# Attention 1 of an eight-core transformer kernel: the last group's steps in another order, and one copy on another engine

## The chip, the cores and the metric

The kernel runs on the 8 cores of one Trainium2 chip, as one program for all of them. The metric is the device time of one execution in microseconds, that of the slowest core, as the median of three runs. The cores exchange nothing while they run: each loads its own inputs, computes, and writes its own part of the output.

## What is computed

Six layers follow each other on an input of 2 sequences x 1024 tokens x 128 features. The change touches the second one, the causal attention `_L0_attn_ref` with 16 heads of 8 features:

```python
x = x + 0.5 * _L0_ffn_ref(_layernorm(x), ...)     # mixture of experts
x = x + _L0_attn_ref(_layernorm(x), ...)          # the attention of this change
x = x + 0.5 * _L0_ffn_ref(_layernorm(x), ...)
x = x + 0.5 * _L1_ffn_ref(_layernorm(x), ...)
x = x + _L1_attn_ref(_layernorm(x), ...)
x = x + 0.5 * _L1_ffn_ref(_layernorm(x), ...)

Q, K, V = (jnp.einsum('bsd,hkd->bhsk', x, W) for W in (WQ, WK, WV))
scores = jnp.where(causal, jnp.einsum('bhqd,bhkd->bhqk', Q, K) / math.sqrt(8), -jnp.inf)
attn = jnp.einsum('bhqk,bhkv->bhqv', jax.nn.softmax(scores), V)
return jnp.einsum('bhsv,hdv->bsd', attn, WO)
```

## The kernel before

Each core holds one sequence of 1024 tokens and computes the first attention (functions `attn0_tensor`, `attn0_scalar`, `attn0_gpsimd`, `attn0_vector`) for all 16 heads. The heads form 4 groups of 4, and each group has two pairs; `b` numbers the 8 pairs, and `g, hp = divmod(b, 2)` gives a pair's group and its place in it. The causal scores of a head are packed into 9 halves of 512 columns (`NH = 9`, `HALVES`). So the attention has 72 steps (`ITEMS`): step `v` is one half `h` of one pair `b`, in both of its heads.

- TensorE (PE) computes the scores of a step into one of three PSUM slots of 128x1024 (`score`, line 936).
- ScalarE (ACT) takes their exponentials into SBUF (`probs`, line 1095).
- GpSimd (POOL) zeroes the upper triangle where the half holds a diagonal tile, which 8 of the 9 halves do (line 1137).
- TensorE then multiplies them with V and sums over the keys (`values(g, h, parts)`, line 981). One call covers half `h` of all four heads of a group, so it needs the exponentials and masks of both pairs. A call can be cut into two parts of 256 columns each. The sums of a group gather in the fourth PSUM slot, `slots[3]`, banks 6 and 7.

When the nine halves of a group are summed, `keep_sums` copies `slots[3]` to SBUF, on ScalarE (line 1085), and counts `n.o`. `tokens(g)` then transposes the sums on TensorE (line 992), and `divide(g)` on VectorE (DVE) divides by the softmax's denominator (lines 1174, 1175). The first `values` of the next group waits for `n.o`, since it starts the same banks anew. For the last group the work is finer: VectorE copies bank 6 (line 1181) and ScalarE bank 7 (line 1100), `last_tokens` transposes them in two halves (line 1002), and `features` and `output` (lines 1010, 295 to 297) follow.

The maxima that softmax subtracts run ahead of the steps on TensorE and VectorE (lines 961, 967, 1160). For each pair they end with a transpose (line 949), a scaling to `mrow0` (line 1156), and two small DMAs on SP's queue (line 891) that put the row beside `q0`. The first score of each pair waits for them: `if h == 0: pe.wait_ge(n.moved, 32 * (b + 1))`.

The order of all this on each engine is written out by tables. Step `v` was pair `v // 9`, half `v % 9`. `VALUES[v]` lists the value sums that TensorE issues after step `v`'s scores; `SUMS` says after which step ScalarE copies a group's sums, and `PIECES` after which step `tokens` stands:

```python
        SUMS = {28: 0, 46: 1, 61: 2}
        PIECES = {32: 0, 50: 1, 63: 2}
            for v in range(ITEMS):
                probs(v)
                if v in SUMS:
                    keep_sums(SUMS[v])
```

The slots of scores, maxima and token transposes go round in the order of `order0`, three slots deep, so a step's scores wait until the third item before it has been read.

Of the kernel before, what the change touches and what calls it, by code (L numbers as in the profile page):

```python
# [54 lines left out]
GROUPS = 4  # L55
# [53 lines left out]
def build(nc, a):  # L109
    with ExitStack() as ctx:  # L110
# [692 lines left out]
        DIAG = [half_diagonal(h_) for h_ in range(NH)]  # L803

        def masked_before(v):

            b, h = divmod(v, NH)
            return sum(d is not None for d in DIAG) * b + sum(d is not None for d in DIAG[:h])

# [22 lines left out]
        PROJECT = {at_: (1 + i_ // 2, i_ % 2) for i_, at_ in enumerate((0, 4, 8, 12, 16, 20))}  # L832

        EARLY_FILL = range(8, 13)
        VALUES = {}
        for g_ in range(GROUPS):
            for h_ in range(NH):
                at_ = 2 * NH * g_ + (NH + 2 + h_ if g_ == GROUPS - 1 else 12 + 3 * h_ // 2 if g_ == GROUPS - 2
                                     else max(13, 12 + 2 * h_))
                if g_ == GROUPS - 1:  # L840
                    VALUES.setdefault(min(at_, ITEMS), []).append((g_, h_, (0, 1)))
                    continue
                for part_ in (0, 1):
                    i_ = 2 * h_ + part_
                    at_ = 2 * NH * g_ + (12 + 3 * i_ // 4 if g_ == GROUPS - 2 else max(12 + min(i_, 1), 11 + i_))
                    VALUES.setdefault(at_, []).append((g_, h_, (part_,)))
        SUMS = {28: 0, 46: 1, 61: 2}
        PIECES = {32: 0, 50: 1, 63: 2}
        FIRST_DONE = 1 + max(h_ for h_ in range(NH) for seg_ in half_segments(h_) if seg_[1] == 0)
# [43 lines left out]
        def attn0_tensor(pe, n):  # L893
# [28 lines left out]
            def score(v):  # L922

                b, h = divmod(v, NH)
                g, hp = divmod(b, 2)
# [46 lines left out]
            def values(g, h, parts=(0, 1)):  # L972

                v = 2 * NH * g + NH + h
                pe.wait_ge(n.exp, v + 1)
                pe.wait_ge(n.mask, masked_before(v + 1))
                if h == 0:
                    pe.wait_ge(*((n.k, GROUPS) if g == 0 else (n.o, g)))
                for kt, qc, q, c, w_ in [seg for part in parts for seg in value_parts(h)[part]]:
                    for j in range(HG):  # L980
                        m = nc.tensor.matmul(bank[6 + qc][32 * j:32 * j + 32, q:q + w_],  # L981
                                             v0[:, kt, HG * g + j, :], probs_of(g, j // 2, h)[:, j % 2, c:c + w_],
                                             start=kt == 0 and q == 0, stop=h == NH - 1, skip_group_check=True)
                if 1 in parts:
                    m.then_inc(n.pv, 1)
# [48 lines left out]
            for v in range(ITEMS):  # L1034
# [14 lines left out]
                if piece_at(v) is not None:  # L1049
                    tokens(piece_at(v))  # L1050
            for g, h, _ in VALUES[ITEMS]:
                if h == NH - 1:
                    last_tokens(0)
                values(g, h)
            features(0)
# [5 lines left out]
        def attn0_scalar(act, n):  # L1061
# [25 lines left out]
            def probs(v):  # L1087

                b, h = divmod(v, NH)
                g, hp = divmod(b, 2)  # L1090
# [26 lines left out]
            for v in range(ITEMS):  # L1117
                probs(v)
                for k in max_items(v):
                    if k in PROJECT:  # L1120
                        high(*PROJECT[k])
                    if k - 2 in PROJECT:
                        parts(*PROJECT[k - 2])
                if v in SUMS:
                    keep_sums(SUMS[v])
# [4 lines left out]
        def attn0_gpsimd(pool, n):  # L1130

            for v in range(ITEMS):
                b, h = divmod(v, NH)
                if DIAG[h] is not None:
# [5 lines left out]
        def attn0_vector(dve, n):  # L1140
# [69 lines left out]
            for v in range(ITEMS):  # L1210
                for k in max_items(v):
                    maxima(k)
                if piece_at(v) is not None:
                    divide(piece_at(v))
# [1132 lines left out]
```

## Time and profile before

| | us |
|---|---|
| median of 3 runs | 539.84 (539.75 to 540.49) |
| the profiled execution's own time | 539.22 |
| its span on the slowest core, 7 | 537.5 |
| spans of the 8 cores | 530.7 to 537.5 |

The span runs from a core's first to its last instruction; the execution's own time also holds what lies around it. Of the span of core 7, the attention of this change takes from about 137 to 281 us, and the steps that the change moves from about 250 us on. Each core's TensorE has its own granted clock, whose mean over the span is 0.954 to 0.978 of the full 2.4 GHz. Its two levels are 2.4 GHz, shown as 1.00, and 1.2 GHz, shown as 0.50.

### The profile page before, as it was taken

The page shows a single profiled execution, that of the slowest core. Times are in us where ns is not written, and L with a number is a line of the kernel's source. Part 1 is how long each engine was busy: PE and PEld are TensorE (multiplying, and loading weights), DVE is VectorE, ACT ScalarE, POOL GpSimd, SP SyncE. Part 2 cuts the span into 40 slices and gives each one's busy share as a digit, 9 for nine tenths or more (in the row PEclk, how much of TensorE's full clock was granted, in tenths as well). Part 3 has the DMA queues.
Part 4 walks back from the last instruction along what each step waited for, and adds up shares of the span by engine and source line. Part 5 has one row for each costly group of instructions (what it writes and reads, how often), then busy time and mean ns, then how long its engine had stood idle before and what let it go on. Part 6 is the DMA issues. An engine that isn't in the chain of part 4 may idle for free.

```text
span 537.5 us, 11386 instructions; the slowest of 8 cores (530.7 to 537.5 us)
## 1 busy us (share of the span) xinstructions
PE 482.6 (90%) x4518; PEld 309.7 (58%) x4518; DVE 353.5 (66%) x975; ACT 327.1 (61%) x466; POOL 191.2 (36%) x239
## 2 busy tenths in 40 slices
PE   7979999898777999998879999899999986889876
PEld 4657777775322333333346777677848842566745
DVE  5736677677695888974048858763194367988563
ACT  3747768642448677766626978685335326778824
POOL 5365554800001222212200433336944048557400
PEclk9979999999998899989789999999999999899998
DMA  7732221211000000000000111100013004032000
GB/s 168 196 105 80 79 81 62 95 41 40 2 2 0 2 3 2 2 2 3 1 2 1 41 40 40 39 2 12 1 45 64 1 1 117 1 75 47 2 0 11
DMA packets 12246, 20.28 MB, mean 38 GB/s; under 512 B 3225, under 2 KB 6690, under 8 KB 12066
## 3 DMA queue, kind: packets, MB, share of 16 engines
q1 hardware_dynamic: 12194, 19.55, 13.0%
q8 instruction: 36, 0.59, 0.4%
q14 instruction: 16, 0.13, 0.1%
HBM read 12.04 MB, written 4.33 MB: 30 GB/s over the span
## 4 chain that ended last, share of the span: by engine, by line
PE 66%; DVE 15%; ACT 9%; issue 4%; SPq 3%; DMA 2%; POOL 1%; ACTq 0%; DVEq 0%
PE psum L536 15%; PE psum L295 9%; PE psum L297 8%; PE psum L296 8%; PE psum L981 6%; DVE mx L1951 3%; ACT arena L1095 3%; PE psum L961 3%; PE psum L936 3%; PE psum L344 2%; DVE mx L1160 2%; DVE x L612 2%; PE psum L967 2%; DMA arena<-in_W 1%; DVE miss L1320 1%
## 5 line engine op out<-in xcount | busy, mean ns | idle before, releaser
L576 ACT ACTIVATE arena<-psum,b 128x1024 f32<-128x1024 f32 (+1 forms) x80 | 82.5, 1040 | 36.9 <-PE psum L297 36.3
L1160 DVE TENSOR_REDUCE mx<-psum 128x8 f32<-128x1024 f32 x72 | 85.0, 1218 | 15.5 <-PE psum L961 10.2
L454 POOL TENSOR_TENSOR arena<-arena 128x512 f16<-128x512 f32 x48 | 54.6, 1158 | 101.4 <-ACT arena L463 101.4
L1095 ACT ACTIVATE arena<-psum 128x1024 f32<-128x1024 f32 x72 | 72.5, 1026 | 28.6 <-PE psum L936 27.5
L536 PE MATMUL psum<-ws,arena 128*128 128x128 f32 x640 | 79.5, 278 | 4.0 <-DVE x L612 4.0
L536 PEld LDWEIGHTS psum<-ws,arena 128*128 128x128 f32 x640 | 76.5, 192 | 8.8 <-issue 5.9
L1137 POOL TENSOR_SCALAR_AFFINE_SELECT arena<-arena 128x256 f32<-128x256 f32 x64 | 26.0, 406 | 138.7 <-ACT arena L1095 138.7
L612 DVE SCALAR_TENSOR_TENSOR x<-psum,gw,x 128x128 f32<-128x128 f32 x144 | 39.1, 342 | 31.3 <-PE psum L536 22.9
L295 PE MATMUL psum<-uH,ws 128*128 128x512 f16 x128 | 49.0, 383 | 0.5 <-ACT arena L576 0.5
L297 PE MATMUL psum<-uL,ws 128*128 128x512 f16 x128 | 49.0, 383 | 0.0
L296 PE MATMUL psum<-uH,ws 128*128 128x512 f16 x128 | 49.0, 383 | 0.0
L981 PE MATMUL psum<-arena 128*32 128x256 f32 (+1 forms) x704 | 45.8, 369 | 0.0
L344 PE MATMUL psum<-identb 128*128 128x512 bf16 x140 | 35.5, 413 | 3.0 <-POOL maskt L2149 3.0
L295 PE MATMUL psum<-ws,arena 128*128 128x128 f16 x192 | 34.5, 223 | 2.9 <-POOL arena L454 2.9
L961 PE MATMUL psum<-arena 32*128 32x128 f16 (+2 forms) x336 | 28.2, 266 | 8.5 <-ACT arena L1095 5.1
L297 PE MATMUL psum<-ws,arena 128*128 128x128 f16 x192 | 34.5, 223 | 0.0
L296 PE MATMUL psum<-ws,arena 128*128 128x128 f16 x192 | 34.5, 223 | 0.0
L368 ACT ACTIVATE uH<-psum 128x512 f16<-128x512 f32 (+1 forms) x11 | 6.4, 580 | 42.3 <-PE psum L353 42.3
L1296 DVE TENSOR_TENSOR below<-psum,rank 128x4 f32<-128x4 f32 x31 | 5.0, 161 | 40.3 <-PE psum L1362 40.3
L1283 ACT ACTIVATE miss<-m2a,edge 128x512 f16<-128x512 uint16 x32 | 22.8, 712 | 14.3 <-DVE edge L1318 14.2
L936 PE MATMUL psum<-arena 32*128 32x512 f16 (+3 forms) x192 | 29.4, 349 | 1.6 <-DVE mx L1160 1.0
L1283 ACT ACTIVATE miss<-key_in,edge 128x512 f16<-128x512 uint16 x32 | 22.7, 711 | 11.2 <-DVE edge L1318 11.1
(325 smaller groups left out, 1104.6 us busy)
## 6 DMA issues: line engine op xcount, KB each, us to landing
kept<-ws SPq DMA_DIRECT2D x8, 512.0 KB, 2.9
ws<-kept SPq DMA_DIRECT2D x8, 512.0 KB, 3.3
arena<-arena SPq DMA_DIRECT2D x24, 128.0 KB, 2.3
arena<-in_W SPq DMA_DIRECT2D x6, 384.0 KB, 6.5
arena<-in_PJ SPq DMA_DIRECT2D x2, 512.0 KB, 5.8
ws<-in_W SPq DMA_DIRECT2D x6, 128.0 KB, 6.4
x<-in_x SPq DMA_DIRECT2D x2, 256.0 KB, 3.6
arena<-in_W SPq DMA_DIRECT2D x2, 256.0 KB, 3.6
```

The costliest lines, as they stand in the source:

```text
L295: pe.matmul(out, lH, rH, start=start, stop=False, skip_group_check=skip)
L296: pe.matmul(out, lL, rH, start=False, stop=False, skip_group_check=skip)
L297: return pe.matmul(out, lH, rL, start=False, stop=stop, skip_group_check=skip)
L344: nc.tensor.matmul(bank[1], identb[:, :], identb[:, :].unsqueeze(1).to_broadcast([P, TPC, P]), start=True, stop=True)
L454: nc.gpsimd.tensor_tensor(fL[:, i % 2, r], fh[:, n % HB, r], fH[:, i % 2, r], ALU.subtract).then_inc(f.lo, 1)
L536: m = nc.tensor.matmul(b[:, t * D:(t + 1) * D], fh[:, n % HB, r], wo[:, w], start=first, stop=past, skip_group_check=True)
L576: nc.scalar.activation(dst, pre, func, bias=bias).then_inc(f.act, 1)
L612: m = nc.vector.scalar_tensor_tensor(out=xs[:, tt, :], in0=out_bank(e, c, tk)[:, t * D:(t + 1) * D], scalar=gw[:, e, tt:tt + 1], in1=xs[:, ...
L936: m = nc.tensor.matmul(o_[:, at:at + w_], k0[r, g, kt * P:(kt + 1) * P], q0[r, g, q:q + w_], start=True, stop=True)
L981: m = nc.tensor.matmul(bank[6 + qc][32 * j:32 * j + 32, q:q + w_], v0[:, kt, HG * g + j, :], probs_of(g, j // 2, h)[:, j % 2, c:c + w_], s ...
L1095: nc.scalar.activation(probs_of(g, hp, h).rearrange("p j n -> p (j n)"), slot0("s", v), ACT.Exp, scale=float(DH0) ** -0.5).then_inc(n.exp, 1)
L1160: nc.vector.reduce_max(mx0[:, b % 2, :, at:at + 3 * step + 1:step], o_.rearrange("p (j s n) -> p j s n", j=2, n=P), AX_X).then_inc(n.mxd, 1)
```

## The change

Step `v` is looked up in a new table, `UNIT0`. For pairs 0 to 5 nothing changes. The last two pairs, 6 and 7, now run five halves of pair 6 (steps 54 to 58), five halves of pair 7 (steps 59 to 63), and then halves 5 to 8 of both in turn (steps 64 to 71). `STEP0` is the way back from pair and half to the step. The value sums of the last group (number 3) are issued in parts from step 61 on, instead of as whole halves from step 65 on, and those of half 7 stand ahead of the end of the loop instead of after it. The last value sums of group 2 stand up to one step earlier. Its copy is made by VectorE after step 59 instead of by ScalarE after step 61, and its `tokens` stands after step 61 instead of 63.

```diff
+        UNIT0 = [(b_, h_) for b_ in range(PAIRS - 2) for h_ in range(NH)]
+        UNIT0 += [(PAIRS - 2, h_) for h_ in range(5)] + [(PAIRS - 1, h_) for h_ in range(5)]
+        UNIT0 += [(PAIRS - 2 + hp_, h_) for h_ in range(5, NH) for hp_ in range(2)]
+        STEP0 = {unit: v_ for v_, unit in enumerate(UNIT0)}
...
+        SUMS_AT = (28, 46, 59)
+        SUMS = {at_: g_ for g_, at_ in enumerate(SUMS_AT)}
+        PIECES = {32: 0, 50: 1, 61: 2}
...
-                at_ = 2 * NH * g_ + (NH + 2 + h_ if g_ == GROUPS - 1 else 12 + 3 * h_ // 2 if g_ == GROUPS - 2
-                                     else max(13, 12 + 2 * h_))
-                if g_ == GROUPS - 1:
-                    VALUES.setdefault(min(at_, ITEMS), []).append((g_, h_, (0, 1)))
-                    continue
                 for part_ in (0, 1):
                     i_ = 2 * h_ + part_
-                    at_ = 2 * NH * g_ + (12 + 3 * i_ // 4 if g_ == GROUPS - 2 else max(12 + min(i_, 1), 11 + i_))
+                    at_ = 2 * NH * g_ + (min(12 + 3 * i_ // 4, 15 + i_ // 2) if g_ == GROUPS - 2
+                                         else max(12 + min(i_, 1), 11 + i_))
+                    if g_ == GROUPS - 1:
+                        at_ = min(ITEMS, max(STEP0[PAIRS - 1, h_] + 2, SUMS_AT[GROUPS - 2] + 2 + 2 * i_ // 3))
                     VALUES.setdefault(at_, []).append((g_, h_, (part_,)))
-        SUMS = {28: 0, 46: 1, 61: 2}
-        PIECES = {32: 0, 50: 1, 63: 2}
...
-                b, h = divmod(v, NH)
+                b, h = UNIT0[v]
...
-                if v in SUMS:
+                if v in SUMS and SUMS[v] < GROUPS - 2:
                     keep_sums(SUMS[v])
...
             for v in range(ITEMS):
                 for k in max_items(v):
                     maxima(k)
+                if SUMS.get(v) == GROUPS - 2:
+                    dve.wait_ge(n.pv, NH * (GROUPS - 1))
+                    nc.vector.tensor_copy(o0[:, GROUPS - 2, :], slots[3]).then_inc(n.o, 1)
```

TensorE around the copy. Before, from the scores of step 62 to the last group's first value sums (L936 scores, L992 `tokens`, L981 value sums; `t0_o` counts copies of sums):

```order
L936 MATMUL psum<-arena 128x512 [waits t0_exp]
L936 MATMUL psum<-arena 128x512
L936 MATMUL psum<-arena 128x512 [waits t0_moved,t0_exp]
L936 MATMUL psum<-arena 128x512
L992 MATMUL psum<-ident,arena 128x128 [waits t0_exp,t0_o]
L992 MATMUL psum<-ident,arena 128x128 x7
L936 MATMUL psum<-arena 128x512 [waits t0_exp]
L936 MATMUL psum<-arena 128x512
L936 MATMUL psum<-arena 128x512 [waits t0_exp]
L936 MATMUL psum<-arena 128x512
L981 MATMUL psum<-arena 32x256 [waits t0_o,t0_mask,t0_exp]
L981 MATMUL psum<-arena 32x256 x7
```

After, from the scores of step 60 on (the lines are 939, 995 and 984 now):

```order
L939 MATMUL psum<-arena 128x512 [waits t0_exp]
L939 MATMUL psum<-arena 128x512
L939 MATMUL psum<-arena 128x512 [waits t0_exp]
L939 MATMUL psum<-arena 128x512
L984 MATMUL psum<-arena 32x256 [waits t0_o,t0_mask,t0_exp]
L984 MATMUL psum<-arena 32x256 x3
L984 MATMUL psum<-arena 32x256 [waits t0_mask,t0_exp]
L984 MATMUL psum<-arena 32x256 x3
L995 MATMUL psum<-ident,arena 128x128 [waits t0_exp,t0_o]
L995 MATMUL psum<-ident,arena 128x128 x7
L939 MATMUL psum<-arena 128x384 [waits t0_exp]
L939 MATMUL psum<-arena 128x384
```

The first value sums of the last group stand ahead of `tokens` now, and both still wait for the copy; three steps' scores stood between the third group's last sums and `tokens`, and two stand ahead of the waiting sums now.

TensorE at the end of the steps. Before, from the scores of step 71 (L1002 is `last_tokens`):

```order
L936 MATMUL psum<-arena 128x512 [waits t0_exp]
L936 MATMUL psum<-arena 128x512
L981 MATMUL psum<-arena 32x128 [waits t0_mask,t0_exp]
L981 MATMUL psum<-arena 32x128 x7
L981 MATMUL psum<-arena 32x256 x4
L981 MATMUL psum<-arena 32x128 [waits t0_mask,t0_exp]
L981 MATMUL psum<-arena 32x128 x7
L981 MATMUL psum<-arena 32x256 x4
L1002 MATMUL psum<-ident,arena 128x128 [waits t0_exp,t0_last]
L1002 MATMUL psum<-ident,arena 128x128 x3
L981 MATMUL psum<-arena 32x256 [waits t0_mask,t0_exp]
L981 MATMUL psum<-arena 32x256 x7
```

After, again from the scores of step 71 (line 1005 is `last_tokens`):

```order
L939 MATMUL psum<-arena 128x512 [waits t0_exp]
L939 MATMUL psum<-arena 128x512
L984 MATMUL psum<-arena 32x128 [waits t0_mask,t0_exp]
L984 MATMUL psum<-arena 32x128 x7
L984 MATMUL psum<-arena 32x256 [waits t0_mask,t0_exp]
L984 MATMUL psum<-arena 32x256 x3
L1005 MATMUL psum<-ident,arena 128x128 [waits t0_exp,t0_last]
L1005 MATMUL psum<-ident,arena 128x128 x3
L984 MATMUL psum<-arena 32x256 [waits t0_mask,t0_exp]
L984 MATMUL psum<-arena 32x256 x3
L984 MATMUL psum<-arena 32x256 [waits t0_mask,t0_exp]
L984 MATMUL psum<-arena 32x256 x3
```

Behind the last scores stood the value sums of halves 6, 7 and 8, and now stand those of halves 7 and 8.

VectorE behind the last maxima. Before (L1174 and L1175 are `divide`, L1181 the copy of bank 6):

```order
L1160 TENSOR_REDUCE mx<-psum 128x2x4 [waits t0_mxs] x6
L1166 TENSOR_REDUCE mxr<-mx 128x16 [waits t0_mxs,t0_mxd]
L1156 TENSOR_SCALAR mrow<-psum 16x128 [waits t0_moved,t0_mxs]
L1174 RECIPROCAL r<-psum 128x8x4 [waits t0_mxs]
L1175 TENSOR_TENSOR z<-psum,r 128x8x32 [waits chain]
L1181 COPY arena<-psum 128x512 [waits t0_pv]
```

After:

```order
L1163 TENSOR_REDUCE mx<-psum 128x2x4 [waits t0_mxs] x6
L1169 TENSOR_REDUCE mxr<-mx 128x16 [waits t0_mxs,t0_mxd]
L1159 TENSOR_SCALAR mrow<-psum 16x128 [waits t0_moved,t0_mxs]
L1218 COPY arena<-psum 128x1024 [waits t0_pv]
L1177 RECIPROCAL r<-psum 128x8x4 [waits t0_mxs]
L1178 TENSOR_TENSOR z<-psum,r 128x8x32 [waits chain]
L1184 COPY arena<-psum 128x512 [waits t0_pv]
```

One copy of 128x1024 is added ahead of `divide`; ScalarE loses one of the same size behind the exponentials of step 61.

## Rows read from the trace of the kernel before

**Rows 1.** The page: the span
```profile
span 537.5 us, 11386 instructions; the slowest of 8 cores (530.7 to 537.5 us)
```

**Rows 2.** Spans of cores 4 and 7, from the view of all cores
```profile
core 4: 537.0 us, clock 0.959
...
core 7: 537.5 us, clock 0.965
```

**Rows 3.** Timeline of PE, core 7: start, length, line, count [idle before]
```profile
249.82 0.39 PE L936 MATMUL psum<-arena 32*128 32x384 f16 x4
250.15 1.08 PE L981 MATMUL psum<-arena 128*32 128x128 f32 x24
...
252.37 0.64 PE L981 MATMUL psum<-arena 128*32 128x256 f32 x8
...
256.75 1.09 PE L992 MATMUL psum<-ident,arena 128*128 128x128 f32 x8 [1.80 <-ACT arena L1085]
...
258.58 0.61 PE L936 MATMUL psum<-arena 32*128 32x512 f16 x2 [0.42 <-ACT arena L1095]
259.12 1.93 PE L981 MATMUL psum<-arena 128*32 128x256 f32 x16
...
263.93 1.58 PE L981 MATMUL psum<-arena 128*32 128x256 f32 x24
...
271.62 0.66 PE L1002 MATMUL psum<-ident,arena 128*128 128x128 f32 x4
272.21 1.07 PE L981 MATMUL psum<-arena 128*32 128x256 f32 x16
```

**Rows 4.** Timeline of ACT, core 7, same columns
```profile
250.32 1.02 ACT L1095 ACTIVATE arena<-psum 128x1024 f32<-128x1024 f32 x1 [1.00 <-PE psum L936]
...
254.75 1.02 ACT L1095 ACTIVATE arena<-psum 128x1024 f32<-128x1024 f32 x1 [0.26 <-PE psum L936]
255.68 1.02 ACT L1085 ACTIVATE arena<-psum 128x1024 f32<-128x1024 f32 x1
256.58 3.78 ACT L1095 ACTIVATE arena<-psum 128x1024 f32<-128x1024 f32 x4
...
273.40 0.60 ACT L1100 ACTIVATE arena<-psum 128x512 f32<-128x512 f32 x1 [2.47 <-PE psum L981]
```

**Rows 5.** Windows, core 7, then core 4: PEclk is third from the end
```profile
258.00:265.00 7.00, 6.58 (x55) 2.13 (x56) 0.66 (x2) 4.29 (x5) 1.30 (x4) 0.51 0.00 0
...
257.00:262.00 5.00, 4.59 (x36) 2.40 (x40) 0.78 (x2) 4.13 (x5) 1.00 (x3) 0.66 0.00 0
```

**Rows 6.** Core 4: timeline of PE; line 1002's instructions
```profile
257.41 1.75 PE L992 MATMUL psum<-ident,arena 128*128 128x128 f32 x8 [1.80 <-ACT arena L1085]
...
L1002 PE MATMUL psum<-ident,arena x8: 272/273/328, 270.4 to 273.2; 128*128 128x128 f32 x8
```

**Rows 7.** DVE's 128x1024 copy from PSUM, line 1144
```profile
L1144 DVE CAST arena<-psum x1: 1223/1223/1223, 137.4 to 137.4; 128x1024 f16<-128x1024 f32 x1
```

**Rows 8.** Timeline of POOL, core 7: a mask
```profile
251.41 0.41 POOL L1137 TENSOR_SCALAR_AFFINE_SELECT arena<-arena 128x256 f32<-128x256 f32 x1 [1.61 <-ACT arena L1095]
```

**Rows 9.** SP's queue; DMA traffic of 249.6 to 253.6, 40 slices; the page's landing
```profile
249.67 1.31 SPq L891 DMA_DIRECT2D arena<-mrow  x2
...
GB/s 0 0 0 0 0 0 0 0 0 0 0 0 0 10 8 3 0 0 164 0 10 8 0 0 0 0 0 3 0 0 0 0 0 0 0 0 0 0 0 0
...
ws<-kept SPq DMA_DIRECT2D x8, 512.0 KB, 3.3
```

**Rows 10.** Core 0: two waits of PE, and windows behind them
```profile
226.98 0.39 PE L961 MATMUL psum<-arena 32*128 32x128 f16 x4 [0.92 <-ACT arena L1095]
...
242.43 0.27 PE L949 MATMUL psum<-ident,mxr 128*16 128x128 f32 x1 [0.86 <-DVE mxr L1166]
...
227.00:231.00 4.00, 4.00 (x33) 1.16 (x35) 1.59 (x3) 1.87 (x2) 0.96 (x3) 0.57 0.01 2
242.00:250.00 8.00, 5.89 (x93) 2.46 (x93) 0.56 (x2) 6.45 (x8) 2.44 (x6) 1.00 0.01 3
```

More of the change, by code:

```diff
@@ L803, in build @@
         DIAG = [half_diagonal(h_) for h_ in range(NH)]
+        UNIT0 = [(b_, h_) for b_ in range(PAIRS - 2) for h_ in range(NH)]
+        UNIT0 += [(PAIRS - 2, h_) for h_ in range(5)] + [(PAIRS - 1, h_) for h_ in range(5)]
+        UNIT0 += [(PAIRS - 2 + hp_, h_) for h_ in range(5, NH) for hp_ in range(2)]
+        STEP0 = {unit: v_ for v_, unit in enumerate(UNIT0)}
         def masked_before(v):
-            b, h = divmod(v, NH)
-            return sum(d is not None for d in DIAG) * b + sum(d is not None for d in DIAG[:h])
+            return sum(DIAG[h_] is not None for _, h_ in UNIT0[:v])
         PITCH = 9
@@ L922, in score @@
             def score(v):
-                b, h = divmod(v, NH)
+                b, h = UNIT0[v]
                 g, hp = divmod(b, 2)
@@ L972, in values @@
             def values(g, h, parts=(0, 1)):
-                v = 2 * NH * g + NH + h
+                v = STEP0[2 * g + 1, h]
                 pe.wait_ge(n.exp, v + 1)
                 pe.wait_ge(n.mask, masked_before(v + 1))
-                if h == 0:
+                if h == 0 and parts[0] == 0:
                     pe.wait_ge(*((n.k, GROUPS) if g == 0 else (n.o, g)))
@@ L1050, in attn0_tensor @@
                     tokens(piece_at(v))
-            for g, h, _ in VALUES[ITEMS]:
-                if h == NH - 1:
+            for g, h, parts in VALUES[ITEMS]:
+                if h == NH - 1 and parts[0] == 0:
                     last_tokens(0)
-                values(g, h)
+                values(g, h, parts)
             features(0)
@@ L1087, in probs @@
             def probs(v):
-                b, h = divmod(v, NH)
+                b, h = UNIT0[v]
                 g, hp = divmod(b, 2)
@@ L1132, in attn0_gpsimd @@
             for v in range(ITEMS):
-                b, h = divmod(v, NH)
+                b, h = UNIT0[v]
                 if DIAG[h] is not None:
```

## The prediction

> **What bounds the kernel now.** I read the page first. The span is 537.5 us on core 7 [rows 1], and the spans of all cores say which ones can set the result: core 7, and core 4 only 0.5 us behind it [rows 2]. The cores exchange nothing, so the result is the span of whichever is slowest afterwards. A gain that only core 7 gets ends at core 4.
>
> Then the timeline of PE, in the stretch that the change moves [rows 3]. PE is back to back there, but for two waits: 1.80 us ahead of `tokens` at 256.75 and 0.42 us ahead of step 65's scores at 258.58. The timeline of ACT gives the first wait's cause [rows 4]: the copy of the third group's sums (line 1085) starts at 255.68, because it stands behind the exponentials of step 61, which start at 254.75. It ends at 256.70, and PE starts 0.05 us later.
>
> The windows show the second cost [rows 5]. From 258 to 265 us core 7's granted clock is 0.51, against 1.00 for nearly all of this attention. Of these 7 us, 2 x (1 - 0.51) x 7 = 6.9 us are at 1.2 GHz. Core 4 has 2 x (1 - 0.66) x 5 = 3.4 us of it from 257 to 262. All eight cores have such a spell right behind the 1.80 us wait, of one of these two lengths. Cores 1, 4 and 5 have the short one.
>
> **What the clock costs.** PE's lengths overlap the next one's start by 0.07 us, so at the full clock a step's scores cost 0.32 us, a half's value sums over four heads 1.01 (1.08 in the row), and a part of them 0.57 (0.64) [rows 3]. On core 7 the value sums of half 0 (259.12), of half 1 behind it, and of half 2 (263.93) last 1.93, 1.94 and 1.58 instead of 1.08, and three steps' scores 0.61 instead of 0.39: 0.85 + 0.86 + 0.50 + 3 x 0.22 = 2.9 us. For core 4 I take the time from `tokens` to `last_tokens`: 257.41 to 270.4, 13.0 us [rows 6], where core 7 needs 256.75 to 271.62, 14.9 [rows 3]. Without its spell core 7 would need 14.9 - 2.9 = 12.0, so core 4's spell costs 1.0 us.
>
> The Trainium skill, "TensorE: Matmul & The Clock Gate", section Terms, puts the penalty at the throttled time times (1 - K/N), which is half of it here. By that the spells cost 3.4 and 1.7 us, and both cores would gain 0.5 to 0.7 us more than below if they lost them. PE waits during a part of both spells, so I go by the rows.
>
> **The change, step by step, on core 7.** I follow PE from step 57's scores at 249.82 [rows 3], at the full clock.
> - Value sums of group 2's half 6: as now, to 251.15. Step 58 to 251.47. Half 7 now undivided, 1.01, to 252.48. Step 59 to 252.80, half 8 to 253.81.
> - Step 59 is now the first of pair 7, so it waits for the two DMAs of that pair, which step 63 did before. They are issued from 249.67 to 250.98 [rows 9]. The traffic comes in the slices of 0.1 us up to 251.8, so the rows should be there 0.7 us ahead of step 59 at 252.48. Cost 0, with that cover. SP's queue holds nothing else that anyone waits for here.
> - The copy. PE's last sums to ACT's copy took 0.19 us at the end (272.21 + 1.01 to 273.40) [rows 3, 4]. VectorE has been idle since the last maxima, so its copy starts at about 254.0. This copy is not in the trace. Nearest is VectorE's copy of 128x1024 from PSUM with a float16 output, 1.22 us [rows 7]; ACT's copy of the same sums takes 1.02 [rows 4]. I take 1.22, with 1.0 to 1.4 as bounds. End 255.2.
> - Meanwhile PE does steps 60 and 61, to 254.45. Their slots were read by the exponentials of steps 57 and 58, long done. Then it waits 0.8 us for the copy, where it waited 1.80. Queued behind that wait are `tokens` and step 62's scores. ACT runs out of work then, as it often does (1.00 us of idle ahead of the exponentials at 250.32 [rows 4]).
> - From 255.25 PE does half 0 (1.01), `tokens` (1.02, from 1.09), ten steps' scores (3.2), four single parts and five undivided calls (4 x 0.57 + 5 x 1.01 = 7.3) and `last_tokens` (0.6). That ends at 268.4. Before, the same value sums came undivided; the cuts cost 4 x (2 x 0.57 - 1.01) / 2, about 0.3 us, in this count.
> - A new wait comes at the end. Steps 70 and 71 have no value sums between them. Step 71's scores start at 266.5, step 70's at 266.2. Exponentials start 0.50 us after the scores (249.82 to 250.32), and back to back they come each 0.92 us ((3.78 - 1.02) / 3) [rows 4]. So step 71's start at 267.6. The mask starts 1.09 us after its exponentials and lasts 0.41 (250.32 to 251.41) [rows 8], so half 8's value sums start at 269.1, 0.7 us late, and end at 270.1. This was hidden before: half 6 and half 7 stood behind step 71.
> - Behind that nothing differs: ACT's copy, `features`, `output`. `last_tokens` finds its copy done, since half 6's sums are complete at step 69.
>
> Before, half 8 ended at 272.21 + 1.01 = 273.2. So core 7 gains 3.1 us, if no spell comes. **Only 0.2 to 0.3 us of that are order:** PE's wait shrinks by 1.0 us and the one of 0.42 goes, but the cuts (0.3), scores that stood together now stand apart (0.2) and the new wait (0.7) take it back. **The other 2.9 us are the clock.**
>
> Does the clock stay up? Core 0 answers from both sides [rows 10]. A wait of 0.86 us stands ahead of line 949 on every core (242.43 on core 0), and no core's clock falls behind it: 1.00 from 242 to 250. A wait of 0.92 us with one of 0.22 close ahead of it (226.98) is followed by 0.57 from 227 to 231. It occurs twice per core, and 9 of the 16 are followed by a spell. The new wait of 0.8 us lies nearer the first. I take it that the clock stays on most cores.
>
> **The sum.** Core 7: 537.5 - 0.2 - 2.9 = 534.4. Core 4: 537.0 - 0.2 - 1.0 = 535.8, now the slowest. The result falls by 537.5 - 535.8 = 1.7 us, from the execution's 539.22 to 537.5. The median of the runs shown is 0.6 above this execution, so I forecast 539.84 - 1.7, rounded to **538.1 us**. What a measurement of this kernel can tell from no change is 0.2%, 1.1 us.
>
> **The rivals.**
> - *The clock falls again, briefly.* For it: the 9 of 16, and a second wait of 0.7 us at the end. Against it: the 0.86 us wait on all eight cores. With a spell of the short size core 4 gains only 0.2 us and core 7 0.2 + 2.9 - 1.0 = 2.1. Slowest is core 4 at 536.8: 0.7 less, 539.1 us. No measurable change.
> - *Core 4 doesn't set the end.* Later spells fall as they happen to, and shifting the program by some us deals them anew. If the slowest core afterwards is one that lost the long spell, the gain is the whole 3.1: 536.7 us. Five of eight cores had the long one.
> - *Step 59 waits for its row (slower).* The traffic row shows bytes, not when PE is released. No wait of PE in this attention names a DMA as its releaser, so the delay from SP's issue is unknown. If release comes more than 2.2 us behind the issue of the second DMA (250.3), step 59 waits. With 3.3 us, taken as a bound from transfers of 512 KB on the same queue [rows 9], it comes at 253.6 and costs 1.1 us, and the copy's wait of 0.8 follows 2 us later. Two waits make a long spell likely on core 4 as well, 2.9 instead of 1.0. Core 4: 537.0 + 1.1 - 0.2 + 1.9 = 539.8, 2.3 above core 7's 537.5: 542.1 us. With the long spell on core 4 any such wait turns the sign; without one it takes 1.8 us of wait (537.0 + 1.8 - 0.2 = 538.6, which is 1.1 above core 7's 537.5).
> - *The change doesn't do what it says*, in that PE still waits 1.8 us because the copy's own count comes late. VectorE has no other work there, so I give it almost nothing.
>
> **How the numbers follow.** Forecast 0.42, brief fall 0.28, whole gain 0.18, late row with a spell 0.08, and 0.04 for losses of other kinds such as a spell of the long size on core 4 without a late row (537.0 - 0.2 + 1.9 = 538.7, so 541.0 us). Faster by over 0.2%: 0.42 + 0.18 + 0.02 = 0.62. Slower: 0.08 + 0.03 = 0.11. Same: 0.27. The range reaches down through the whole gain, with 0.6 for a copy of 1.0 us and luck elsewhere, to 536.0, and up over the brief fall to 540.4.
>
> **What would show it.** Right: PE idle 0.6 to 1.0 us ahead of the value sums behind step 61, `tokens` without a wait, no wait ahead of step 59, 0.5 to 1.0 us ahead of the last value sums with the mask as releaser, and PEclk 1.00 over the 14 us behind the copy on most cores. `tokens` to `last_tokens`, 14.9 us, no longer compares; step 57's scores to the end of half 8 does: 23.4 us now, 20.3 by my sum. Wrong: a wait for the DMA ahead of step 59, or a clock of 0.5 behind the copy on most cores.

## The result, and the profile after

| | before | after |
|---|---|---|
| median of 17 runs each | 539.38 us | 536.08 us |
| ratio | | 0.9958, 95% interval 0.9942 to 0.9974 |
| profiled execution: slowest core's span | 537.5 us | 537.4 us |
| profiled execution: mean of the 8 spans | 534.2 us | 531.0 us |
| the stretch, mean of 8 cores | 22.75 us | 20.43 us |
| low-clock spells in the stretch | 8 of 8 cores | 0 of 8 |

The change made the kernel 0.42% faster, 2.3 us. (The comparisons leave disturbed executions out, the medians of the table do not, so these lie further apart.) A second measurement of it, in the last rows of the table below, gave less: 0.9988, with an interval from 0.9958 to 1.0019. *The stretch* is the time from the scores of step 57 to the end of the value sums of half 8 of the last group. It was 21.5 to 23.6 us before, and it is 20.43 or 20.44 on every core now. A *spell* is a time at the low clock.

The profiled execution of the changed kernel is among the slowest of its 17, so its slowest span is no shorter than before; the other cores show the gain. From the page and the view of all cores:

```profile
span 537.4 us, 11395 instructions; the slowest of 8 cores (526.7 to 537.4 us)
...
core 1: 526.7 us, clock 0.981
...
core 3: 537.4 us, clock 0.962
core 4: 533.1 us, clock 0.965
...
core 7: 526.8 us, clock 0.981
```

The same places as in [rows 3], on the slowest core, 3, whose stretch starts at 251.45. The timeline of PE: start, length, line, count, and in brackets the idle time before it:

```profile
254.11 0.39 PE L939 MATMUL psum<-arena 32*128 32x512 f16 x2
254.43 1.07 PE L984 MATMUL psum<-arena 128*32 128x256 f32 x16
255.43 0.60 PE L939 MATMUL psum<-arena 32*128 32x512 f16 x4
256.94 1.07 PE L984 MATMUL psum<-arena 128*32 128x256 f32 x16 [0.90 <-ACT arena L1098]
257.94 1.09 PE L995 MATMUL psum<-ident,arena 128*128 128x128 f32 x8
...
266.83 1.07 PE L984 MATMUL psum<-arena 128*32 128x128 f32 x24
267.84 0.39 PE L939 MATMUL psum<-arena 32*128 32x512 f16 x4
268.67 1.08 PE L984 MATMUL psum<-arena 128*32 128x128 f32 x24 [0.43 <-POOL arena L1140]
269.67 0.66 PE L1005 MATMUL psum<-ident,arena 128*128 128x128 f32 x4
270.89 1.07 PE L984 MATMUL psum<-arena 128*32 128x256 f32 x16 [0.56 <-POOL arena L1140]
271.89 0.66 PE L1013 MATMUL psum<-ident,z 128*128 128x128 f32 x4
```

And those of ACT, DVE and POOL:

```profile
254.60 1.02 ACT L1098 ACTIVATE arena<-psum 128x1024 f32<-128x1024 f32 x1 [0.30 <-PE psum L939]
255.92 1.94 ACT L1098 ACTIVATE arena<-psum 128x1024 f32<-128x1024 f32 x2 [0.30 <-PE psum L939]
...
255.57 1.23 DVE L1218 COPY arena<-psum 128x1024 f32<-128x1024 f32 x1 [4.30 <-PE psum L984]
...
255.69 0.41 POOL L1140 TENSOR_SCALAR_AFFINE_SELECT arena<-arena 128x256 f32<-128x256 f32 x1 [0.92 <-ACT arena L1098]
...
268.11 0.41 POOL L1140 TENSOR_SCALAR_AFFINE_SELECT arena<-arena 128x256 f32<-128x256 f32 x1 [0.51 <-ACT arena L1098]
269.42 0.41 POOL L1140 TENSOR_SCALAR_AFFINE_SELECT arena<-arena 128x256 f32<-128x256 f32 x1 [0.90 <-ACT arena L1098]
270.33 0.41 POOL L1140 TENSOR_SCALAR_AFFINE_SELECT arena<-arena 128x256 f32<-128x256 f32 x1 [0.51 <-ACT arena L1098]
```

Ahead of `tokens` (257.94) there is no wait now; a wait of 0.90 us stands ahead of the last group's first value sums (256.94). The profile names ScalarE as its releaser. These value sums wait for the exponentials of step 59, which end at 254.60 + 1.02 = 255.62, for the mask of step 59 (255.69 + 0.41 = 256.10) and for VectorE's copy (255.57 + 1.23 = 256.80). The copy is the last of these, and PE starts 0.14 us behind it. What ScalarE ends at 255.92 + 1.02 = 256.94 is step 60, for which nobody waits here. At the end stand two waits for masks, 0.43 us ahead of half 7 (268.67), for the mask at 268.11, and 0.56 ahead of half 8 (270.89), for the one at 270.33.

The window behind the copy, where [rows 5] have 0.51 and 0.66 (the granted clock is the third number from the end):

```profile
257.00:272.00 15.00, 14.01 (x219) 6.77 (x220) 2.02 (x5) 10.55 (x11) 4.47 (x11) 1.00 0.01 3
```

### The profile page after: what moved, and what is told of

It is laid out like the page before. It is cut to its first block, busy times and chain, and to the rows that moved or that the text cites. A ratio compares the mean times of both kernels' runs of the same rounds, so it can differ in the third digit from the quotient of the medians.

```text
span 537.4 us, 11395 instructions; the slowest of 8 cores (526.7 to 537.4 us)
## 1 busy us (share of the span) xinstructions
PE 484.1 (90%) x4518; PEld 309.7 (58%) x4518; DVE 356.3 (66%) x976; ACT 326.3 (61%) x465; POOL 191.3 (36%) x239
## 4 chain that ended last, share of the span: by engine, by line
PE 65%; DVE 15%; ACT 9%; issue 3%; SPq 3%; POOL 2%; DMA 2%; ACTq 0%; DVEq 0%; POOLq 0%
PE psum L536 16%; PE psum L295 8%; PE psum L297 8%; PE psum L296 8%; PE psum L984 6%; ACT arena L1098 3%; PE psum L964 3%; PE psum L939 3%; DVE mx L1957 2%; PE psum L970 2%; DVE x L612 2%; DVE mx L1163 2%; DVE miss L1326 1%; PE psum L672 1%; PE psum L344 1%
## 5 line engine op out<-in xcount | busy, mean ns | idle before, releaser
L536 PE MATMUL psum<-ws,arena 128*128 128x128 f32 x640 | 80.9, 281 | 4.0 <-DVE x L612 4.0
L536 PEld LDWEIGHTS psum<-ws,arena 128*128 128x128 f32 x640 | 77.8, 195 | 8.8 <-issue 5.9
L984 PE MATMUL psum<-arena 128*32 128x256 f32 (+1 forms) x704 | 44.0, 354 | 1.9 <-POOL arena L1140 1.0
L964 PE MATMUL psum<-arena 32*128 32x128 f16 (+2 forms) x336 | 29.9, 279 | 8.2 <-ACT arena L1098 4.7
L344 PE MATMUL psum<-identb 128*128 128x512 bf16 x140 | 33.1, 392 | 3.0 <-POOL maskt L2155 3.0
L295 PE MATMUL psum<-ws,arena 128*128 128x128 f16 x192 | 33.5, 219 | 1.5 <-POOL arena L454 1.5
L297 PE MATMUL psum<-ws,arena 128*128 128x128 f16 x192 | 33.4, 219 | 0.0
L296 PE MATMUL psum<-ws,arena 128*128 128x128 f16 x192 | 33.4, 219 | 0.0
```

Of the source, the lines that this page charges most:

```text
L295: pe.matmul(out, lH, rH, start=start, stop=False, skip_group_check=skip)
L296: pe.matmul(out, lL, rH, start=False, stop=False, skip_group_check=skip)
L297: return pe.matmul(out, lH, rL, start=False, stop=stop, skip_group_check=skip)
L536: m = nc.tensor.matmul(b[:, t * D:(t + 1) * D], fh[:, n % HB, r], wo[:, w], start=first, stop=past, skip_group_check=True)
L964: m = nc.tensor.matmul(o_[:, j * CH + c_:j * CH + c_ + nb * P], q0[r, g, t * P:(t + 1) * P], k0[r, g, k0_ * P:(k0_ + nb) * P], start=first ...
```

## The experiments

The table has ten other kernels and, at its end, two repetitions. They ran in three sets of four rows; those of a set share a chip and the runs of the kernel before. Two measures stand beside the ratio. The stretch comes from one profile, all eight cores, and agrees between them to 0.02 us where no spell comes. The mean core span is that of all eight cores over the 8 to 12 runs compared, less that of the kernel before in the same set (23 to 33 runs), with a standard error of 0.25 to 0.45 us.

| kernel | stretch, us | cores with a spell in it | mean core span, us | ratio (95%) |
|---|---|---|---|---|
| copy alone | 19.78 | 0 | -2.5 | 0.9946 (0.9909 to 0.9983) |
| order alone | 20.50 | 0 | -1.5 | 0.9970 (0.9949 to 0.9991) |
| before, wait filled | 20.70 | 0 | -1.3 | 0.9970 (0.9948 to 0.9993) |
| long wait | 21.7 / 23.3 / 24.7 | 4 | +0.1 | 0.9971 (0.9938 to 1.0004) |
| long wait, filled | 21.72 | 0 | +0.5 | 1.0005 (0.9976 to 1.0033) |
| bank 6 early | 19.70 | 0 | -2.5 | 0.9984 (0.9958 to 1.0011) |
| bank 6 early, end moved | 19.31, three cores 20.5 to 20.9 | 0 | -2.6 | 0.9983 (0.9949 to 1.0017) |
| whole halves | 19.81 | 0 | -2.6 | 0.9950 (0.9922 to 0.9979) |
| combined | 18.69 | 0 | -3.3 | 0.9941 (0.9917 to 0.9966) |
| combined, tail filled | 18.69 | 0 | -3.1 | 0.9922 (0.9882 to 0.9961) |
| the change, again | 20.43 | 0 | -1.3 | 0.9988 (0.9958 to 1.0019) |
| copy alone, again | 19.78, three cores 21.3 to 21.4 | 3 | -2.9 | 0.9933 (0.9903 to 0.9963) |

In eleven of the twelve rows the mean core span shows less gain than the stretch does against the 22.75 us of the kernel before; over all twelve the difference is 0.6 us. What stays open of this is told below, behind the steps of the prediction.

**Copy alone.** The old order of steps; only ScalarE's copy after step 61 goes to VectorE.

```diff
-                if v in SUMS:
+                if v in SUMS and SUMS[v] < GROUPS - 2:
                     keep_sums(SUMS[v])
...
+                if SUMS.get(v) == GROUPS - 2:
+                    dve.wait_ge(n.pv, NH * (GROUPS - 1))
+                    nc.vector.tensor_copy(o0[:, GROUPS - 2, :], slots[3]).then_inc(n.o, 1)
```

> The old order of steps; the third group's sums are copied by VectorE instead of ScalarE after step 61. The stretch is from the scores of step 57 to the end of the value sums of half 8, a mean of 22.75 us over the cores before and 20.43 after the change. Theory (the gain is the clock, and the order of steps pays almost nothing): the wait ahead of the token transposes falls from 1.80 to about 0.8 us, no core has a low-clock spell behind it, and the stretch is 19.6 to 20.2 us on every core, as short as with the whole change or shorter; the run is 0.3 to 0.6% faster than before. Rival (the new order is what shortens the stretch): the wait shrinks, but the stretch stays over 21 us, and the run is within 0.2% of before.

Its core 6: PE around the wait, VectorE's copy, ScalarE's exponentials of step 61 and the four steps behind it, and a window behind:

```profile
253.85 0.68 PE L936 MATMUL psum<-arena 32*128 32x128 f16 x8
255.51 1.06 PE L992 MATMUL psum<-ident,arena 128*128 128x128 f32 x8 [0.98 <-ACT arena L1095]
...
257.26 0.39 PE L936 MATMUL psum<-arena 32*128 32x512 f16 x2 [0.36 <-ACT arena L1095]
257.77 1.07 PE L981 MATMUL psum<-arena 128*32 128x256 f32 x16
...
253.99 1.23 DVE L1215 COPY arena<-psum 128x1024 f32<-128x1024 f32 x1 [4.76 <-PE psum L981]
...
254.34 4.69 ACT L1095 ACTIVATE arena<-psum 128x1024 f32<-128x1024 f32 x5 [0.26 <-PE psum L936]
...
256.00:270.00 14.00, 13.37 (x212) 6.71 (x210) 2.02 (x5) 9.78 (x12) 3.66 (x9) 1.00 0.01 3
```

The wait fell from 1.80 to 0.98 us, and the clock stayed at 1.00. What is left of the wait is no longer the copy, which ends at 253.99 + 1.23 = 255.22: `tokens` also needs the slot that the exponentials of step 61 read, and these end last, at 254.34 + 1.02 = 255.36 (one takes 1.02 us). The stretch is 0.65 us *shorter* than with the whole change. The theory stands: the four lines that move the copy carry the gain, and the new order of steps adds nothing to it.

**Order alone.** The changed kernel, with the copy back on ScalarE, after step 59.

```diff
-                if v in SUMS and SUMS[v] < GROUPS - 2:
+                if v in SUMS:
                     keep_sums(SUMS[v])
```

> The new order of steps, with the copy back on ScalarE, after the exponentials of step 59. Theory: the value sums end 0.2 us before those exponentials do, so ScalarE's copy ends at about the time at which VectorE's did; PE waits 0.7 to 1.0 us, no spell follows, but the exponentials of steps 60 and 61 are 0.9 us later. The stretch is 20.3 to 20.9 us and the run is 0.3 to 0.5% faster than before. Rival (VectorE's copy is what matters): the wait is 1.8 us again, spells return on most cores, stretch over 22 us, no gain.

PE waits 0.70 us, no spell, 20.50 us. The new order shortens the wait by itself too, since the exponentials that the copy stands behind on ScalarE, now those of step 59, end within 0.2 us of the sums. So order and engine are two cures of one wait, and both together (20.43) are worth no more than the copy alone (19.78).

**Before, wait filled.** Extra matmuls in the 1.80 us wait of the kernel before.

```diff
+                pe.wait_ge(*freed0(n, "t", g))
+                if g == GROUPS - 2:
+                    for _ in range(4):
+                        nc.tensor.matmul(slot0("t", g)[:, 0:CH], identb[:, :], identb[:, :].unsqueeze(1)
+                                         .to_broadcast([P, TPC, P]), start=True, stop=True)
                 pe.wait_ge(n.o, g + 1)
-                pe.wait_ge(*freed0(n, "t", g))
```

> The kernel before, with four extra matmuls of 128x512 (bf16, their result overwritten) between the end of the exponentials of step 61 and the end of the copy, in the 1.80 us wait. Nothing is released earlier. Theory (what PE does in that wait sets the clock behind it): PE idles about 0.9 us instead of 1.8 there, the low-clock spell is gone on most cores, and the stretch falls from a mean of 22.75 to 20.4 to 21.2 us though not one wait ends earlier; 0.2 to 0.5% faster than before. Rival (the clock falls there for another reason, such as the work behind the wait): spells stay on most cores, and the time is that of before.

Core 3: the four fillers, `tokens` (line 996 here), the next wait, and a window behind:

```profile
254.59 1.04 PE L992 MATMUL psum<-identb 128*128 128x512 bf16 x4 [0.89 <-ACT arena L1099]
255.50 1.09 PE L996 MATMUL psum<-ident,arena 128*128 128x128 f32 x8
...
257.34 0.39 PE L936 MATMUL psum<-arena 32*128 32x512 f16 x2 [0.42 <-ACT arena L1099]
...
255.00:270.00 15.00, 14.38 (x217) 7.35 (x215) 2.02 (x5) 10.78 (x13) 3.66 (x10) 1.00 0.01 3
```

This shows the cause. Nothing ends earlier than before: `tokens` still starts when ScalarE's copy is done, and the 0.42 us wait is still there. But PE idles 0.89 us instead of 1.80, and the spell is gone on all eight cores. The stretch is 20.70 us where it was 22.75. So **the spells cost 22.75 - 20.70 = 2.05 us of the stretch, and what the change gains beyond them is 20.70 - 20.43 = 0.27 us.** A long spell cost 2.6 to 2.9 us, typically 23.39 - 20.70 = 2.7. A short one cost 21.47 - 20.70 = 0.8 on cores 1 and 4 and 22.03 - 20.70 = 1.3 on core 5. In whole-kernel time the fillers gained less than in the stretch, 1.3 us of mean core span with an error of 0.4.

**Long wait**, and **long wait, filled.** The changed kernel with VectorE's copy made twice (`link` waits for the first one to end); then the same with nine fillers ahead of PE's wait.

```diff
-                    nc.vector.tensor_copy(o0[:, GROUPS - 2, :], slots[3]).then_inc(n.o, 1)
+                    link(dve, nc.vector.tensor_copy(o0[:, GROUPS - 2, :], slots[3]))
+                    nc.vector.tensor_copy(o0[:, GROUPS - 2, :], slots[3]).then_inc(n.o, 1)
```

> The changed kernel with VectorE's copy made twice, one behind the other, before it is reported. Theory: PE's wait ahead of the last group's first value sums grows from 0.90 to about 2.15 us; the stretch grows by 1.2 us for the wait, to 21.7, and low-clock spells of 3.4 or 6.8 us come back on most cores and add 1.0 to 2.9 us each, so a mean of 23 to 24 us, and the gain over before is gone (within 0.2%, or slower). Rival (the clock stayed up because of the new order, not because of the shorter wait): 21.7 us on every core with PEclk 1.00, and still 0.2% faster than before.

Core 0, then core 2: the value sums behind the wait, and a window behind them:

```profile
252.84 1.07 PE L984 MATMUL psum<-arena 128*32 128x256 f32 x16 [2.16 <-DVE arena L1219]
...
257.46 1.94 PE L984 MATMUL psum<-arena 128*32 128x256 f32 x16
...
253.00:262.00 9.00, 9.00 (x98) 3.95 (x94) 0.78 (x2) 3.61 (x4) 1.22 (x3) 0.62 0.01 2
```

```profile
251.54 1.07 PE L984 MATMUL psum<-arena 128*32 128x256 f32 x16 [2.16 <-DVE arena L1219]
...
252.00:262.00 10.00, 10.00 (x162) 4.71 (x158) 0.78 (x2) 7.11 (x8) 2.64 (x7) 1.00 0.01 2
```

Both waited 2.16 us; core 0 fell and core 2 did not. Four of eight cores fell, against the "most" that was expected, and the mean of the stretch is 22.8 us, just under the 23 to 24 expected. The rival, that the new order keeps the clock up whatever the wait, is refuted. But a wait of this length is no certain fall, while in the kernel before all eight cores fell. The 1.80 us wait alone stands ahead of most of these falls: they come 0.2 us behind its end on cores 1 and 4, 1.2 to 1.4 us on cores 0, 2, 3 and 7, where the wait of 0.42 us is still to come or just begins, and only on cores 5 and 6 behind that one too. The ratio's interval reaches from faster to no change, the mean core span says no gain.

> As the run with the copy made twice, with nine extra matmuls of 128x512 (bf16, overwritten later) ahead of the wait for it, from the end of step 59's exponentials on. The copy still ends 1.2 us later than in the changed kernel. Theory (PE's idle time sets the clock): PE idles under 0.6 us there, no core has a spell, and the stretch is 21.6 to 21.9 us on all eight cores, where four of eight had 23.3 or 24.7 without the fillers; the mean of the core spans is about 1.1 us under that run's. Rival (the spells come from the late release, not from idling): spells on about half of the cores again.

With the fillers (128x512, bf16, as above) the stretch is 21.72 us on all eight cores with no spell, as expected, with the copy as late as in the run above. The mean core span did not follow: +0.5 beside +0.1 us, where the stretch says 1.1 us less. In its profile the parts of the program ahead of and behind the stretch differ from those of the other kernels by no more than they do among themselves. That miss stays open.

**Bank 6 early.** The changed kernel with the copy in two parts, the first made after half 6.

```diff
-                    dve.wait_ge(n.pv, NH * (GROUPS - 1))
-                    nc.vector.tensor_copy(o0[:, GROUPS - 2, :], slots[3]).then_inc(n.o, 1)
+                    dve.wait_ge(n.pv, NH * (GROUPS - 2) + FIRST_DONE)
+                    nc.vector.tensor_copy(o0[:, GROUPS - 2, 0:CH], bank[6]).then_inc(n.six, 1)
+                    dve.wait_ge(n.pv, NH * (GROUPS - 1))
+                    nc.vector.tensor_copy(o0[:, GROUPS - 2, CH:2 * CH], bank[7]).then_inc(n.o, 1)
...
-                    pe.wait_ge(*((n.k, GROUPS) if g == 0 else (n.o, g)))
+                    pe.wait_ge(*((n.k, GROUPS) if g == 0 else (n.six, 1) if g == GROUPS - 1 else (n.o, g)))
```

> The changed kernel with VectorE's copy in two: bank 6 as soon as half 6 of the third group is summed, bank 7 after half 8; the last group's half 0 writes bank 6 alone and waits for the first copy only. Theory (the 0.90 us wait is the copy, 1.23 us, though the profile names ScalarE): the wait falls to 0.1 to 0.3 us, left by the mask of step 59, and the stretch from 20.43 to 19.6 to 19.9 us. Rival (the wait is ScalarE's exponentials, as named): it stays near 0.9 us and the stretch at 20.4.

Its core 0, the same value sums:

```profile
247.67 1.07 PE L984 MATMUL psum<-arena 128*32 128x256 f32 x16 [0.17 <-issue]
```

The wait fell from 0.90 to 0.16 or 0.17 us and the stretch to 19.70. So the 0.90 us were VectorE's copy, not the ScalarE that the profile names.

**Bank 6 early, end moved.** In addition, half 6's value sums go behind the scores of step 71.

```diff
+                        at_ = ITEMS - 1 if h_ == 6 else at_
```

> As the run with bank 6 copied early, and the value sums of half 6 stand behind the scores of step 71 instead of step 69, as they did before the change. Theory (the two waits for masks at the end, 0.43 and 0.56 us, come from step 70 and 71's scores being issued late): the scores of step 71 come 1 us earlier, its exponentials 0.3 us earlier as ScalarE then runs without a break, and the stretch is 0.2 to 0.5 us shorter than without the move, 19.2 to 19.6. Rival (ScalarE is the bound there already): no shorter, within 0.1 us.

On five cores 19.31 us, as expected: the two waits for masks give way to one of 0.28 for exponentials and one of 0.17. Three cores needed 20.5 to 20.9, and not for a spell. Core 3, SP's queue and PE, and then the DMA traffic from 246 to 252, in 40 slices of 0.15 us:

```profile
246.40 1.31 SPq L895 DMA_DIRECT2D arena<-mrow  x2
...
250.82 0.39 PE L940 MATMUL psum<-arena 32*128 32x512 f16 x2 [1.54 <-DMA arena<-mrow]
...
GB/s 0 0 0 0 0 0 0 0 0 0 0 9 5 0 0 5 7 109 0 0 0 0 0 2 0 0 0 0 0 0 0 0 0 0 0 0 0 0 0 0
```

This is the slower rival of the prediction. Step 59 waits for the row of pair 7, by 1.1, 1.3 and 1.5 us, and is released 4.4 us behind SP's first issue (250.82 - 246.40). Most of the traffic is over about 2 us earlier, but a last slice, of 2 GB/s, comes at 249.45 to 249.6, and PE starts 1.2 to 1.4 us behind it. None of the three cores' clocks fell in the stretch. In the ten profiles with the new order PE waits so on 3 of 80 cores, all in this one execution.

The record has more on it. These three are also the only ones of the 80 cores with such a late slice; on the other 77 the last one comes 2.0 to 2.1 us behind SP's first issue. With the old order the late slice is common: on all eight cores in the profile of the kernel before (2.6 to 3.2 us behind the issue), on 7 and 8 of 8 in two others, on none in the first one of the copy alone. It costs nothing there, as the old order has four steps more of room. Why it comes in some executions and not in others is not shown.

**Whole halves.** The changed kernel with the last group's value sums undivided.

```diff
-                    VALUES.setdefault(at_, []).append((g_, h_, (part_,)))
+                    if g_ == GROUPS - 1:
+                        if part_ == 1:
+                            VALUES.setdefault(at_, []).append((g_, h_, (0, 1)))
+                        continue
+                    VALUES.setdefault(at_, []).append((g_, h_, (part_,)))
```

> The changed kernel with the last group's value sums undivided, each half at the step of its second part. Theory (each cut costs PE 0.06 to 0.07 us, eight parts 0.3 us in all): the stretch is 0.1 to 0.4 us shorter than 20.43, less by what the end's wait for the mask takes back, no spells; the time is within 0.1% of the changed kernel's. Rival (the parts are what keeps PE from waiting for exponentials): new waits of over 0.3 us for exponentials between steps 62 and 69, and a stretch above 20.6 us.

The stretch is 0.62 us shorter, above the 0.1 to 0.4 that I had expected, with the same three waits. Core 3 shows why (line 943 scores, 988 value sums):

```profile
253.57 0.60 PE L943 MATMUL psum<-arena 32*128 32x384 f16 x6
254.11 1.07 PE L988 MATMUL psum<-arena 128*32 128x256 f32 x16
...
257.77 0.39 PE L943 MATMUL psum<-arena 32*128 32x512 f16 x4
258.09 1.07 PE L988 MATMUL psum<-arena 128*32 128x256 f32 x16
```

The six matmuls at 253.57 are steps 62 and 63, both of pair 7: 0.54 us to the next start. The four at 257.77 are steps 66 and 67, one of pair 6 and one of pair 7: 0.32 us, as long as *one* step alone. The two pairs lie in different partitions of q and k, so their scores use different rows of the array, and two steps in a row cost what one does. The Trainium skill, "TensorE: Matmul & The Clock Gate", Part 3, says so: matmuls at different tile positions overlap. The rows agree. The cuts in the changed kernel put value sums between them. Of the 0.62 us, about 0.3 are this and 0.3 the cuts themselves: from `tokens` to half 7 the value sums take 6.3 us in the changed kernel (4 x 0.57 + 4 x 1.01) and 6.0 here (6 x 1.00).

**Combined**, and **combined, tail filled.** The last three edits together; then with five fillers in each of PE's two waits behind the group (for which `features(0)` also waits for the last exponentials):

```diff
             last_tokens(1)
+            fill()
             output(0)
             features(1)
+            fill()
             output(1)
```

> The changed kernel with three things put together: bank 6 of the third group's sums copied early, the last group's value sums undivided, and half 6's behind the scores of step 71. Theory (each takes away a wait or a cut that was measured by itself: 0.73, 0.62 and 0.39 us): the stretch is 18.6 to 19.0 us where PE does not wait for the row of pair 7; on a few cores it waits for that DMA ahead of step 59, by up to 1.5 us. No spells. 0.3 to 0.6% faster than before, 0 to 0.3% faster than the changed kernel in this call. Rival (ScalarE is the bound by then): no shorter than 19.3.

> The combined kernel, with five extra matmuls of 128x512 (bf16, read by nothing) in each of the two waits of PE behind the last group, ahead of the output products. Theory (the spells at the end of this attention come from those waits of 1.3 and 1.4 us too): the time from the end of half 8 to the next layer's first warm-up matmul is 6.15 us on all eight cores, where some have 6.73 without the fillers, and no core has PEclk 0.50 there. In time that is under 0.1% and not to be told from the combined kernel. Rival: spells there as before, on 2 to 6 of the 8 cores.

The combined kernel has the shortest stretch, 18.69 us, with no wait for a DMA in this profile. It is faster than both kernels: 0.59% than the one before, and in mean core span 1.9 us less than the changed kernel in the same set (530.5 against 532.5, error 0.3). With the tail filled, the time from the end of half 8 to the next layer's first matmul is 6.15 us on all eight cores, where five of eight have 6.65 to 6.73 without. In the time of the whole kernel that is not to be told apart. The change leaves these spells alone: such longer times stand on 5 of 8 cores in the profile of the kernel before and on 5 and 6 of 8 in the two of the change.

> The changed kernel itself, on the same chip as the combined one and the copy alone. 0.3 to 0.6% faster than before; stretch 20.43 us on cores that do not wait for the row of pair 7. A wait for that DMA ahead of step 59 on 0 to 3 of the eight cores, if it is a matter of chance and not of the variant it was seen in.

> The old order of steps with the third group's sums copied by VectorE, again. Theory: stretch 19.78 us on all eight cores, none waits for a DMA, and its mean core span is that of the changed kernel less 0.6 us, within the error of 0.3 us. Rival (something else of the new order is worth having): its mean core span is above the changed kernel's by more than 0.3 us.

The change alone measured only 0.12% faster here, under the 0.3 to 0.6% expected, with an interval that takes in no change; its stretch is 20.43 us again, no spell, no DMA wait. The copy alone measured 0.67% faster. Its mean core span is 1.6 us under the changed kernel's (error 0.4), not 0.6 as expected. The rival for it, that the new order has some other worth, fails again. But the expected 19.78 us came on five cores only: three had a spell this time, behind the same waits of 0.98 and 0.36 us. So 3 of the 16 cores of its two profiles fell. Behind waits of 0.90 us no core fell: 0 of 24, in the two profiles of the change and that of the whole halves.

## Why the prediction was right, and where it was not

Forecast 538.1 us from 539.84, 0.32% faster; measured 0.42%, interval 0.26 to 0.58%, and 0.12% in the repetition. Step by step:

- *ScalarE's copy behind step 61 makes PE wait, and that wait brings the low clock.* Shown: the fillers take all eight spells away without any earlier release, and the copy alone took away all eight in one profile and left three in another.
- *Nearly all of the gain is the clock; the order is worth 0.2 to 0.3 us.* Shown in the stretch: 2.05 and 0.27 us.
- *The stretch becomes 20.3 us.* It is 20.43. VectorE's copy took 1.23 us where I had taken 1.22, but released PE 0.14 us later, not 0.05: a wait of 0.90 instead of 0.8. At the end I had one wait for a mask, 0.7 us; there are two, 0.43 + 0.56, because the scores of steps 70 and 71 take 0.32 us together, not 0.6, and step 69's mask is late as well.
- *The cuts cost 0.3 us, scores that now stand apart 0.2.* Together 0.62 were measured: 0.3 for the cuts, as forecast, and 0.3 for scores that no longer run side by side.
- *The clock stays up on most cores.* It did on all eight, in two profiles.
- *A spell costs 2.9 or 1.0 us.* It was 2.6 to 2.9, or 0.8 to 1.3. The Trainium skill's half of the throttled time ("TensorE: Matmul & The Clock Gate", Terms) gave 3.4 and 1.7: too much here by 0.5 to 0.8 and 0.4 to 0.9. I had put that to PE's waiting during a part of both spells. That is so on core 7, whose spell takes in the 0.42 us wait; on core 4 PE never waits in the spell, but the slower work swallows that wait. On cores 5 and 6 the spell starts behind the wait, and even there 0.4 to 0.5 us are missing; for that no run here shows a reason.
- *Core 4 sets the end, so only 1.7 us of core 7's gain reach the result.* **This step failed.** It took one profiled execution's ranking of the cores for a property of the cores. Over 81 runs of the kernel before, each of the eight cores was the slowest 7 to 13 times, and the spans scatter by 2.5 us. With such scatter what counts is the mean gain over the cores, 2.3 us in the stretch, and 2.5 and 1.3 in the mean core spans of the change's two measurements. The 1.7 us came out near the measured 2.3 by chance.
- *Step 59 may wait for its row.* It did, on 3 of 80 cores, by 1.1 to 1.5 us. My bound of 1.1 us from landing times was short of it, and the long spell that I had coupled to it did not come. And the cover of 0.7 us was misread: the row of [rows 9] has one more slice with traffic, 3 GB/s at 252.3 to 252.4, so the last packet came 2.6 us behind SP's first issue, not 2.1. As an estimate, by the 1.2 to 1.4 us from such a slice to PE's start in the run above, step 59 would have waited on every core, had the DMAs of this profile come in the new order. That nobody waited in the two profiles of the change, where the late slice is missing, was luck as far as the prediction goes.

What stays open: the stretch says 2.3 us for the change, and the mean core spans of its two measurements 2.5 (against the kernel before of the three sets, 533.6) and 1.3. All eight cores of the kernel before had a spell in the one profile that there is of it. In its other runs it may be fewer, which would make the mean gain smaller than 2.3. The mean granted clocks over the whole span bear on it: 0.9669 over the 81 runs of the kernel before, 0.9713 over the 26 of the change. That is 2 x 0.0044 x 533 = 4.7 us less per core at 1.2 GHz, where the spells of the one profile come to (5 x 6.8 + 3 x 3.4) / 8 = 5.5. So most of the other runs' cores will have had a spell too, though perhaps not all. The measure is coarse: the long wait has 0.971 as well.

## What to carry to other kernels

A copy that clears PSUM for the next matmuls belongs on the engine that is idle at that moment; ask what stands ahead of it in its queue, not how fast the engine is. Where TensorE waits, look at the granted clock in the windows behind the wait: here the low clock cost more (2.05 us) than the wait ahead of it lasted (1.80), and four matmuls of 128x512 into a free slot took it away. And with independent cores whose clocks fall by chance, predict the mean over the cores, and don't read a ranking of them from one profile.

## What the runs showed of the hardware

- After waits of 1.80 and 0.42 us the clock fell to 1.2 GHz on 8 of 8 cores, for 3.4 or 6.8 us (on six of them before or as the second wait begins); after one of 2.16 on 4 of 8; after 0.98 and 0.36 on 3 of 16; after 0.90 on 0 of 24. No core fell in the stretch of a kernel with its wait filled, nor behind the filled waits of the tail (8 cores each).
- Two DMAs of 2 KB released PE 4.0, 4.2 and 4.4 us behind SP's first issue on 3 of 80 cores, the only ones whose last slice of traffic came 2.6 to 3.1 us behind it instead of 2.0 to 2.1. In the profile after, step 59 needed no wait 2.8 us behind that issue (SP at 251.29, the scores at 254.11).
- Scores of two pairs in different rows of the array run at once: four matmuls have a length of 0.39 us (267.84 in the timeline after), against 0.60 for four of one pair (255.43).
